# Second attention: recall moved between A x V and the second block's growth, output projection by three products of halves, result turned beside the keys

## What was changed

The recall of a turn moves on TensorE from ahead of the first block's growth to between A x V and the second block's growth; VectorE takes the first state mask ahead of the recall's products. The result Y is turned (transposed) right behind the keys, in the same pair of banks ("v"), at the head of the turn instead of late in it, and the ring's order follows. The output projection is no longer two float32 matmuls for a tile but six rounded ones (high x high, low x high, high x low for each half), for which ScalarE writes YTH and VectorE the rest YTL, and the weights are split ahead of the stage. Further: the query products with a zero state at a sequence's start are dropped, the copy of L is cut from 384 to 336 columns and made by two instructions, and the first ELU goes into the end of the MLP stage.

```diff
@@ slots1
-                if n < NT:
+                if n < NT or n > FAR:
                     yield ("v", n)
+                if n == 0:
+                    yield ("t", i)
...
-                yield ("l", n)
-                if n < NT:
+                if 0 <= n - 2 < NT:
+                    yield ("l", n)
+                if 0 < n < NT:
@@ emptied1
-            if kind == "l":
-                return ([(n_le, n - 1)] if 0 <= n - 2 < NT else []) + ([(n_yte, n - FAR)] if n > FAR else [])
+            if kind == "v":
+                return ([(n_vke, n + 1)] if n < NT else []) + ([(n_ytl, n - FAR)] if n > FAR else [])
@@ values_keys
+                if y >= 0:
+                    pe.wait_ge(n_p, 3 * y + 3)
+                    for k in range(2):
+                        t = pe.transpose(bank[:, 512 + 128 * k:640 + 128 * k], Y[y % 2][:, 128 * k:128 * k + 128],
+                                         ident[:, :])
+                    t.then_inc(n_yx, 1)
@@ enter
-                    for k in range(2):
+                    for k in range(2 if j % 16 else 0):
@@ attn1_pe, a turn
-                if n < NT:
+                if n < NT or y >= 0:
                     values_keys(n)
+                if n == 0:
+                    turn_x(i)
...
+                if 0 <= m < NT:
+                    grow(m, 0)
+                    values(m)
                 if 0 <= r < NT:
                     recall(r)
                 if 0 <= m < NT:
-                    grow(m, 0)
-                    values(m)
                     grow(m, 1)
                 if n < NT:
                     scores(n)
...
-                if y >= 0:
-                    pe.wait_ge(n_p, 3 * y + 3)
-                    for k in range(2):
-                        t = pe.transpose(bank[:, 512 + 128 * k:640 + 128 * k], Y[y % 2][:, 128 * k:128 * k + 128],
-                                         ident[:, :])
-                    t.then_inc(n_yx, 1)
...
                     bank = attn1_take(pe, "o", y)
-                    pe.wait_ge(n_yte, y + 1)
+                    pe.wait_ge(n_ytl, y + 1)
                     for k in range(2):
-                        t = pe.matmul(bank[:, 0:256], a1YT[y % 2][:, 128 * k:128 * k + 128], a1WO[:, k, :],
-                                      start=(k == 0), stop=(k == 1))
+                        ks = slice(128 * k, 128 * k + 128)
+                        t = mm3(pe, bank[:, 0:256], YTH[:, ks], YTL[:, ks], OH[:, k, :], OL[:, k, :], k == 0, k == 1)
@@ attn1_act, behind the copy of values and keys
+                if y >= 0:
+                    act.wait_ge(n_yx, y + 1)
+                    if y:
+                        act.wait_ge(n_op, y)
+                    act.activation(YTH[:, :], half1(1, "v", n)[:, 0:256], ACT.Copy).then_inc(n_yth, 1)
...
-                    act.activation(L[:, p % 10, :], half1(0, "l", n)[:, 0:384], ACT.Copy).then_inc(n_le, 1)
+                    act.activation(L[:, p % 10, 0:256], half1(0, "l", n)[:, 0:256], ACT.Copy)
+                    act.activation(L[:, p % 10, 256:336].rearrange("p (q c) -> p q c", q=4),
+                                   half1(0, "l", n)[:, 256:384].rearrange("p (q c) -> p q c", q=4)[:, :, 0:20],
+                                   ACT.Copy).then_inc(n_le, 1)
@@ attn1_dve, behind the coefficients CF
+                if 0 < n <= NT:
+                    state(2 * n - 2)
+                if y >= 0:
+                    dve.wait_ge(n_yth, y + 1)
+                    dve.tensor_tensor(YTL[:, :], half1(1, "v", n)[:, 0:256], YTH[:, :].bitcast(F32),
+                                      ALU.subtract).then_inc(n_ytl, 1)
+                if 0 <= r < NT:
                     dve.wait_ge(n_cf, r + 1)
                     recalled(r, 0)
                     recalled(r, 1)
                 if 0 < n <= NT:
-                    state(2 * n - 2)
                     state(2 * n - 1)
```

More of the change, by code:

```diff
@@ L153, in macaron @@
         PR2 = sb(a1, "a1P2", [P, 1024])
-        a1YT = [sb(a1, f"a1YT{i}", [P, D]) for i in range(2)]
+        YTH = sb(a1, "a1yth", [P, D], R32)
+        YTL = sb(a1, "a1ytl", [P, D], R32)
         VP1 = [sb(a1, f"a1vp{i}", [P, 2, 256]) for i in range(2)]
@@ L158, in macaron @@
         sx = [sb(a1, f"a1sx{i}", [P, 16]) for i in range(3)]
-        S0 = sb(a1, "a1s0", [P, 2, 64])
+        S0 = sb(a1, "a1s0", [P, 2, 32])
         a1S = [sb(a1, f"a1S{i}", [P, 2, 64]) for i in range(3)]
@@ L162, in macaron @@
         RC = sb(a1, "a1rc", [P, 10, 80])
-        a1WO = sb(a1, "a1wo", [P, 2, D])
+        OH = sb(a1, "a1oh", [P, 2, D], R32)
+        own = sb(a1, "a1own", [P, 2, 36])
         MBC = sb(a1, "a1mb", [P, 2, 128])
@@ L169, in macaron @@
         lay1 = top.enter_context(ExitStack())
-        sb(lay1, "over", [P, 19744])
+        sb(lay1, "over", [P, 19752])
         W1T = sb(lay1, "W1T", [P, 2, FF], R32)
@@ L184, in macaron @@
         a1WL = sb(a1w, "a1wl", [P, 2, 768], R32)
-        L = sb(a1w, "a1l", [P, 10, 384])
-        own = sb(a1w, "a1own", [P, 2, 36])
+        OL = sb(a1w, "a1ol", [P, 2, D], R32)
+        L = sb(a1w, "a1l", [P, 10, 336])
         PR = [PRY[:, 0:1024], PR2[:, :]]
@@ L1399, in ffn1_ready @@
             e.wait_ge(s_tw, 16)
+        OS = PR2[:, 0:512].rearrange("p (k n) -> p k n", k=2)
         a1WS = PRY[:, :].rearrange("p (k n) -> p k n", k=2)
@@ L1413, in attn1_set_sp @@
             sp.dma_start(a1WS, aw.rearrange("(k p) n -> p k n", p=P)).then_inc(d_aw, 16)
-            sp.dma_start(a1WO[:, :, :], awo.rearrange("(k p) n -> p k n", p=P)).then_inc(d_aw, 16)
+            sp.dma_start(OS, awo.rearrange("(k p) n -> p k n", p=P)).then_inc(d_aw, 16)
         def attn1_set_act(act, n):
+            if n == 4:
+                act.activation(OH[:, :, :], OS, ACT.Copy).then_inc(s_a1h, 1)
+                return
             k, cs = part1(n)
@@ L1435, in attn1_set_dve @@
                     for k in range(2):
-                        c = 36 + 8 * k + b
+                        c = 4 + 8 * k + b
                         t = dve.tensor_scalar(S0[:, k, c:c + 8:2], MN[:, k, :], par[:, b:b + 1], None, ALU.mult)
@@ L1447, in attn1_set_dve @@
                 for s in a1S:
-                    t = dve.tensor_copy(s[:, :, :], S0[:, :, :])
+                    t = dve.tensor_copy(s[:, :, 32:64], S0[:, :, :])
                 t.then_inc(s_mb, 1)
@@ L1462, in attn1_set_dve @@
                     dve.tensor_tensor(v, v, off, ALU.mult).then_inc(s_a1v, 1)
-            if n > 3:
+            if n == 8:
+                dve.wait_ge(s_a1h, 5)
+                dve.tensor_tensor(OL[:, :, :], OS, OH[:, :, :].bitcast(F32), ALU.subtract).then_inc(s_a1l, 1)
+            elif n > 3:
                 k, cs = part1(n - 4)
@@ L1512, in ffn1_unit @@
                 if S == 5 and m == 3:
-                    pe.wait_ge(n_yte, NT)
                     pe.wait_ge(s_xd, 64 * 5)
@@ L1565, in ffn1_unit_act @@
                 norm(act, *chunk(16 * S + i + 2), (f - 5,))
-            if S == 3 and f == 6 and 3 < i < 8:
+            if S == 3 and f == 6 and 3 < i < 9:
                 attn1_set_act(act, i - 4)
@@ L1589, in ffn1_unit_dve @@
                         low_dve(dve, 16 * S + i + 1, k, PS[2 + k])
-                if S == 3 and f == 3 and 1 < i < 10:
+                if S == 3 and f == 3 and 1 < i < 11:
                     attn1_set_dve(dve, i - 2)
@@ L1598, in ffn1_unit_dve @@
                 v = i % 2
+                if S == 3 and i == NS - 1:
+                    attn1_elu(dve, 0, 0)
+                    attn1_elu(dve, 0, 1)
                 dve.wait_ge(s_d1, tb + q + 1)
@@ L1632, in macaron @@
         n_loc, n_rsum, n_wz, n_wx, n_cf = sem("n_loc"), sem("n_rsum"), sem("n_wz"), sem("n_wx"), sem("n_cf")
-        n_mo, n_pr, n_p, n_yx, n_yte, n_op = sem("n_mo"), sem("n_pr"), sem("n_p"), sem("n_yx"), sem("n_yte"), sem("n_op")
+        n_mo, n_pr, n_p, n_yx, n_op = sem("n_mo"), sem("n_pr"), sem("n_p"), sem("n_yx"), sem("n_op")
+        n_yth, n_ytl = sem("n_yth"), sem("n_ytl")
         FAR = 10
@@ L1663, in emptied1 @@
         def emptied1(kind, n, g=0):
-            if kind == "l":
-                return ([(n_le, n - 1)] if 0 <= n - 2 < NT else []) + ([(n_yte, n - FAR)] if n > FAR else [])
-            return [{"t": (s_xl, 128 + 2 * n + 2), "p": (n_el, 4 * n + 2 * g + 2), "v": (n_vke, n + 1),
+            if kind == "v":
+                return ([(n_vke, n + 1)] if n < NT else []) + ([(n_ytl, n - FAR)] if n > FAR else [])
+            return [{"t": (s_xl, 128 + 2 * n + 2), "p": (n_el, 4 * n + 2 * g + 2), "l": (n_le, n - 1),
                      "s": (n_am, 2 * n + g + 1), "m": (n_pr, 2 * n + g + 1), "o": (s_xd, 256 + n + 1),
@@ L1671, in attn1_ready @@
         def attn1_ready(e):
-            e.wait_ge(s_a1l, 4)
+            e.wait_ge(s_a1l, 5)
             e.wait_ge(s_mb, 2)
@@ L1715, in values_keys @@
             def values_keys(n):
-                i, j = n // 4, n % 4
+                i, j, y = n // 4, n % 4, n - FAR - 1
                 F = 64 + i
@@ L1720, in values_keys @@
```

(52 more changed lines are left out.)

## The program it belongs to

```python
sq, sk = elu1(q), elu1(k)                                # q, k, v = x @ w.T
out_m = einsum('bhsd,mhde->mbhse', sq, memories)         # recall from 4 memories
rel   = einsum('bhsd,mhd->mbhs', sq, memory_norms)
out_m = out_m / clip(rel, EPS, None)[..., None]
weights = softmax(rel.mean(axis=-1), axis=0)
mem_out = einsum('mbhse,mbh->bhse', out_m, weights)
kv_cum, k_cum = cumsum(kv, axis=2), cumsum(sk, axis=2)   # causal
local = einsum(sq, kv_cum) / clip(einsum(sq, k_cum), EPS, None)[..., None]
out = sigmoid(gate) * mem_out + (1 - sigmoid(gate)) * local
x = x + out @ w_o.T
```

## The kernel as it stood

| | |
|---|---|
| measured time, median of 3 | 2625.66 us |
| profiled execution: its time, its span | 2619.61 us, 2617.7 us |
| PE / DVE / ACT / POOL busy, share of the span | 93% / 71% / 54% / 49% |
| PE busy in 1800-1900 / 2000-2100 / 2200-2300 us (attention, full turns) | 88.75 / 87.95 / 88.36 us of 100 |
| DVE busy in the same | 56.76 / 55.44 / 53.97 us of 100 |
| PE busy in 2300-2400 us (the last turns and the start of the MLP); granted clock | 84.05 us of 100; 0.88 |

### Profiler output for the unedited kernel

One profiled execution on the slowest core, in us unless ns is written; L12 is line 12 of the kernel. 1 busy time (PEld: TensorE's weight loads), 2 busy tenths in 40 slices (PEclk: granted clock), 3 DMA queues, 4 the chain that ended last, 5 costly groups with the idle time before them and its releaser, 6 DMA issues. The chain is left out here.

```text
span 2617.7 us, 77792 instructions
## 1 busy us (share of the span) xinstructions
PE 2437.0 (93%) x32104; PEld 2121.1 (81%) x32104; DVE 1850.0 (71%) x4316; ACT 1404.1 (54%) x2361; POOL 1286.5 (49%) x1392
## 2 busy tenths in 40 slices
PE   4999999999999989999999999998888888879999
PEld 3888888888888868888888999777777777758998
DVE  8999898576777789999985766455555555546664
ACT  4555555433343445565656888644444434418886
POOL 5878888612121158889985333023333343353332
PEclk9999999999999999999999999999999999989999
DMA  5000000010010110000000000000000000000011
GB/s 185 1 7 1 1 1 1 2 24 23 22 24 23 24 42 1 1 1 1 1 1 18 1 1 1 10 19 15 16 16 15 15 17 15 15 6 25 33 33 41
DMA packets 67567, 45.98 MB, mean 18 GB/s; under 512 B 13184, under 2 KB 66192, under 8 KB 67216
## 3 DMA queue, kind: packets, MB, share of 16 engines
q1 hardware_dynamic: 67216, 41.00, 5.6%
HBM read 15.78 MB, written 8.40 MB: 9 GB/s over the span
## 5 line engine op out<-in xcount | busy, mean ns | idle before, releaser
L1580 DVE TENSOR_TENSOR gHl<-gHf,gHh 128x512 fp32r<-128x512 f32 x256 | 186.9, 731 | 183.8 <-ACT gHh L1556 183.7
L232 POOL TENSOR_SCALAR ve<-mv 128x4 f32<-128x4 f32 x96 | 22.2, 231 | 594.8 <-DVE mv L222 591.7
L46 PE MATMUL ps<-WGH,XTH 128*128 128x512 f32 (+1 forms) x768 | 298.9, 389 | 7.3 <-ACT fSG L682 4.5
L48 PE MATMUL ps<-WGL,XTH 128*128 128x512 f32 (+1 forms) x768 | 289.7, 377 | 0.0
L47 PE MATMUL ps<-WGH,XTL 128*128 128x512 f32 (+1 forms) x768 | 288.8, 376 | 0.0
L828 POOL TENSOR_TENSOR fHTL<-fHTF,fHTH 128x768 fp32r<-128x768 f32 x128 | 236.2, 1845 | 63.1 <-ACT fHTF L691 63.1
L682 ACT ACTIVATE fSG<-ps 128x704 f32<-128x704 f32 x128 | 97.1, 758 | 309.8 <-PE ps L48 309.8
L1529 PE MATMUL ps<-W2T,gHh 128*128 128x256 f32 x1024 | 255.5, 283 | 0.0
L1531 PE MATMUL ps<-W2T,gHl 128*128 128x256 f32 x1024 | 253.1, 281 | 0.0
L46 PE MATMUL ps<-WDH,fHTH 128*128 128x256 f32 x768 | 221.8, 289 | 2.8 <-issue 2.8
L48 PE MATMUL ps<-WDL,fHTH 128*128 128x256 f32 x768 | 216.4, 282 | 0.0
(11 more groups left out here) (243 smaller groups left out, 7036.7 us busy)
## 6 DMA issues: line engine op xcount, KB each, us to landing
X<-in_x SPq DMA_DIRECT2D x16, 512.0 KB, 8.9
a0vp<-a0vt SPq DMA_DIRECT2D x256, 32.0 KB, 2.2
a1vp<-a1vk SPq DMA_DIRECT2D x256, 32.0 KB, 2.2
out<-X SPq DMA_DIRECT2D x16, 512.0 KB, 2.9
tws<-in_w SPq DMA_DIRECT2D x2, 1024.0 KB, 7.5
WN<-in_wgu SPq DMA_DIRECT2D x3, 384.0 KB, 6.6
a0km<-in_wqkv SPq DMA_DIRECT2D x2, 384.0 KB, 3.2
a1pry<-in_aw SPq DMA_DIRECT2D x1, 768.0 KB, 4.5
```

Of the source, the lines that this page charges most:

```text
L46: e.matmul(o, hh, mh, start=first, stop=False)
L48: return e.matmul(o, hh, ml, start=False, stop=last)
L1580: dve.tensor_tensor(Hl[m % 8][:, :], Hf[m % 4][:, :], Hh[m % 8][:, :].bitcast(F32), ALU.subtract).then_inc(s_hl, 1)
```

## Expected

TensorE's fixed order was taken to bound the kernel in the second attention. The terms -51.7 + 24 - 10 - 2 + 18 summed to -21.7 us, giving 2604 us with a range of 2591 to 2621.

## Measured

Change in run time: -1.2%.

The changed kernel takes 2595.47 us (median of four runs, 2591.76 to 2596.39) against 2625.97 us of the kernel before on the same chip: ratio 0.9881, 95% interval [0.9864, 0.9898]. It is faster by 30.5 us.

What follows compares the result with a forecast made beforehand.

Steps and rivals of the forecast that it cites:

- the exchange of waits: Second attention, TensorE: three waits taken away, -51.7 us in about 54 turns, against a wait ahead of the scores, +24.
- the new wait: Scores wait for VectorE to empty the bank of the recall's first half: about 0.45 us in 54 turns, +24.
- the last turns: Last ten turns, where nothing fills TensorE: from 4.05 to near 5.9 us a turn, about +18 us.
- the projection by halves: Output projection as six rounded products instead of four float32 passes: some 0.15 us in each of 64 turns, -10.
- The waits that go: TensorE, 1740 to 2300 us: recall for bank 24.7, second growth for mask 16.1, projection for turned result 10.9; -51.7 us.
- VectorE, near 55% busy: Second attention: VectorE has room for its 0.4 us more work a turn.
- one link of the ring: Last ten turns: turning 0.5, halves 0.38 + 0.1 + 0.42, products 1.29, GpSimd's sums 2.95 and signals, near 5.9 us.
- The dropped zero products: Query products with a zero state at a sequence's start, left out: about -2 us.

Runs made afterwards that it cites:

- a second trace of nearly the same kernel: Kernel before with only the query products with a zero state at a sequence's start left out: 2616.88 us, 1.0008 [0.9991, 1.0025].

## Afterwards

### Why the prediction was right, and which terms were not

The forecast was 2604 us in a range of 2591 to 2621, faster. The time came out at 2595.5. Direction and range held, and the exchange of waits happened as described. That the number came so close is in part luck: with the new wait and the last turns at their measured 41 and 17 us, the forecast's own terms add up to -5.5 us, or 2620, at the edge of its range. A gain that the forecast did not name made up for it.

**Main cause.** TensorE, which does the turns of the second attention in one fixed order, no longer stands before the recall and before the second growth, and it stops less in the scores; 40 full turns took 419.4 us before and 393.0 after. Of these 26.4 us the exchange of waits gives 10.0 (43.2 less in the stretches of the turnings and of A x V, at whose ends the three waits stood, 33.2 more in that of recall and growths, which ends with the wait of the scores), the shorter scores and products with the state 12.8, and the projection by halves with the value products 5.9; other work took 2.2 longer. Putting the recall and the first state mask in their new places, with nothing else changed, took the kernel from 2615.2 to 2586.5 us, a ratio of 0.9881 as for the whole change. In its 40 turns TensorE spent 34.9 us less ahead of the recall and the second growth, 26.3 more ahead of the scores, and 14.0 less in the scores and the products with the state behind them. Putting recall and mask back in the changed kernel brought back both waits, 24.2 and 15.7 us, and 2601.1 us, a ratio of 0.993. What the rest of the change gains in the full turns on top of the move, the last ten turns take back.

**The waits that go: right.** The forecast took away three waits of 51.7 us (the recall for a bank, the second growth for its state mask, the projection for the turned result). After the change 0.4 us of them are left. The first two went with recall and mask moved alone. The third, 10.9 us, was still there in that run, and went in both runs that kept the early turning of the result: the one with recall and mask put back, and the one with the projection put back to float32.

**The new wait of the scores: mis-sized.** After the change the scores wait for VectorE to empty the recall's first bank. The forecast gave this 24 us, 0.45 in each of 54 turns; its own figures (0.65 for half of VectorE's products, 0.15 for signals, less 0.45 at most for the growth between) give 0.35 or little more. It measured 41.2, or 0.78 a turn. Two things make it so. With recall and mask moved alone it was already 33.2: a normal turn loses 0.58 us, and each turn behind the softmax over the memories 0.96, once 1.31, as VectorE is late there. The further 8 us come from the subtraction for the result's low half, which stands ahead of the recall's products on VectorE and waits itself for ScalarE; the forecast said that VectorE, near 55% busy, had room for it. With two float32 products as the projection, and so without this subtraction, the wait was 33.7. A share of busy time says nothing of the order in which an engine does its work.

**The projection by halves: right on TensorE, nothing in the kernel.** The forecast gave it 10 us. In 40 turns the projection with the value products behind it took 64.9 us before and 59.0 after, 0.15 a turn as forecast. But with two float32 products put back the kernel took 2585.7 us, a ratio of 0.988, where the change had 0.9881 and 0.9909. Against that kernel the change gains 4.4 us in 40 turns in the projection and the value products, and the subtraction that the halves need lengthens the stretch with the wait of the scores by 6.6.

**The last ten turns: right in size, one link of the ring wrong.** The forecast added 18 us for a ring that closes when the turning of one tile stands ahead of the next recall and waits for GpSimd's sums. These turns went from 43.5 to 60.5 us, 17 more, in steps of 6.33 against a forecast 5.9. With only the order of these turns put back they took 47.7 and the kernel 2575.0 us. The step is longer than forecast since VectorE's products wait for the recall behind the turning, and not for the halves, as the forecast had it. At a granted clock of 0.56 in these turns (0.74 before) the turning takes 0.66 us instead of the 0.5 forecast, and the recall 1.24 instead of 0.73 in the full turns.

**What the forecast left out.** The scores and the products with the state behind them went from 97.6 to 84.8 us in 40 turns. The dropped zero products, 2 us in the forecast, are about 1 us of it; dropping them alone gave 2616.9 against 2613.8 us, no gain. The rest goes with short stops: before, in 23 of the 40 turns one of the two groups took 0.1 to 1.3 us more than its usual 1.05 or 1.03 us, and 7.2 us of that are idle time that the trace puts down to issue. In the whole attention this idle time was 11.1 us before, 10.3 in a second trace of nearly the same kernel, and 1.2 after; with the move alone it was 1.9, with all the rest without the move 4.0. The forecast read the three waits named first in the view of waits before and not these stops, 10.1 us just below them. This part, some 12 us in 40 turns, is why the two halves of the change do not add, and it covered, by luck, the new wait that came out too long.

The traces show what the stops go with. All 20 of them between 1740 and 2300 us before end 2.2 to 2.9 us after the start of a packet on the instruction queue, and only 19% of all scores and products with the state start so soon behind one. The page of the profile before has 4.21 MB in 257 packets on this queue, 16.4 KB each, and between two of them TensorE starts 251 products and weight loads on average. So these are, as far as traces can show it, stops for TensorE's next instructions. By the Trainium skill's page "Runtime: NRT & Kernel Launch", section "Instruction fetch mechanics", instructions stream in blocks of 16 KiB, and the cost of crossing into the next is mostly hidden. The trace agrees: 20 stops stand against 93 packets in these 560 us.

What stays open is why the packets come in time after either half of the change. After the move TensorE waits some 0.6 us ahead of the scores, in the middle of its small products, which may give the next packet time to come; no run tried that, and the kernel with the move undone, in which that wait is rare, has few stops too.

### What to carry to other kernels

Where one engine runs a fixed order over a ring of buffers, list its waits by what releases them, and for each new place of a piece of work ask which buffer it now frees too late: here 51 us of waits were exchanged for 41, and half of the gain in the full turns came from stops that no wait for another engine explains. Saving 0.15 us of one engine's work a turn was worth nothing here, as the operand it needs is made ahead of something that this engine waits for. Look at the run-out of a pipeline by itself: an order that is good when other work fills the gaps cost 17 us in ten turns where nothing did, and an order of its own for these turns gave 13 of them back. Read the idle time that stands under no engine's name as well.

### What the runs showed of the hardware that was not expected

- Six rounded products of 128x256 and two float32 products of the same shape (four passes in the trace) hold TensorE nearly equally long: from the projection's first start to the next product's, 0.77 and 0.74 us (30.6 and 29.5 us in 40 turns). What the rounded ones save shows in the products behind them: 0.71 instead of 0.89 us for the six value products of a turn.
- Behind the wait of 1.70 us at the scores the granted clock fell to its lower level of 1.2 GHz for some 3 us: a group of sixteen small products took 0.65 us (at 2063.26 us) instead of 0.40. So it was behind all six waits of 1.69 or 1.70 us between 1740 and 2270 us, and once behind one of 0.84; in a second trace of the same kernel behind four of six. The whole stretch of 40 turns has a mean granted clock of 0.97. With the move alone the waits in that place were up to 1.3 us and the mean was 1.00.
- TensorE's stops put down to issue, 0.2 to 1.1 us long, each end 2.2 to 2.9 us after the start of a packet on the instruction queue (39 of 39 in two traces of the old order, 8 of 10 with the move undone), and nearly all fall among small products, of 64 rows or fewer.
- Two traces of the changed kernel, from two launches, differ by 4.5 us in the same 40 turns (393.0 and 388.5), and the kernel before took 2607 to 2627 us over all launches; times of parts are therefore set against runs of before on the same chip.
